# One core's chain of Hough convolution and Haar block: bank signals, variance ended by one operation, one relu, moved constants and fillers

## The chip, the cores and the metric

The program runs on all 8 cores of one Trainium2 chip. Each core has TensorE (PE; its weight loads are PEld), VectorE (DVE), ScalarE (ACT), GpSimd (POOL) and SyncE (SP, which issues most transfers here). The metric is the device time of the slowest core in microseconds (us), as the median of several executions.

## The reference, cut to what matters

Two layers follow each other on x of shape (8, 128, 32, 32). The first is a Hough layer with batch norms over the whole batch, the second a Haar wavelet block with spatial and channel gates.

```python
# layer 0
y   = conv1x1(x, W_to, b_to)                                   # 128 -> 32 channels
ht  = einsum('bcp,pq->bcq', relu(y), vote) / max(vote.sum(0), 1)
z   = relu(batchnorm(conv(ht, W_filt) + b_filt, gamma_f, beta_f))
iht = einsum('bcq,pq->bcp', z, vote) / 32
h2  = conv3x3(concatenate([y, iht]), W_cat) + b_cat            # 64 -> 32 channels
v   = x + conv1x1(h2, W_from, b_from)                          # 32 -> 128 channels
x1  = gamma * (v - mean(v)) * rsqrt(var(v) + 1e-5) + beta      # over batch and pixels
# layer 1, per image
wav   = haar_dwt(x1)
fused = relu(bn_eval(conv1x1(wav, fusion_w, fusion_b)))
sp    = conv7x7([mean_c(fused), max_c(fused)])
spat  = sigmoid(sp) * fused
mlp   = lambda p: ca_w2 @ relu(ca_w1 @ p)
ch    = sigmoid(mlp(mean_hw(spat)) + mlp(max_hw(spat)))
proj  = relu(bn_eval(conv1x1(ch * spat, proj_w, proj_b)))
out   = haar_idwt(proj) + x1
```

## The kernel before, in words

Every core computes layer 0 for all eight images, since its batch norms need the whole batch, and layer 1 for its own image (index `OWN` of X). Each engine has one written-out queue; the engines meet at semaphores. The order of the work is fixed by hand.

Until about 90 us a core loads x and the kept columns of the vote matrix, projects x to y, rounds the votes on ACT and DVE, multiplies with the votes (`hough`, L634), convolves along rho (`rho_conv`, L683), normalizes z and multiplies back (`back`, L772). Meanwhile ACT and DVE look at those parts of the votes that the products leave out. Between these pieces TensorE runs the half of the 3x3 convolution that reads y (`conv_step` with `pad`), and behind them the half that reads iht (`pad_i`).

The 3x3 convolution packs 16 small matmuls of 32x32 weights and 512 columns into each of its nine taps: row group j (0 to 3) holds image j of a group, column group q a quarter, and the sums of j build up in PSUM bank 4 + j. Within a tap the matmuls go bank by bank, j = 0 first. When the last tap is done, one semaphore, `h2_ps`, is raised once.

Then comes `tail`, written out once per engine:
- ACT evicts banks 4 and 6 (`h2_act`), DVE banks 5 and 7 (`h2_dve`), all four behind that one signal; TensorE makes v's product (L825) from h2, DVE adds it to X (L1358, eight times) with a sum per image, and ACT squares the deviations from a first estimate of the mean (L1072) with a sum each. TensorE fills its pauses with matmuls whose result nobody reads (`keep_clock`, L603).
- DVE adds the eight sums, and when the eighth sum of squares is there it makes the variance plus EPS in three operations (L1371 to L1373), ACT takes the root (L1075), DVE makes reciprocal, scale and shift (L1375 to L1377), and DVE (first half, L1380) and ACT (second half, L1077) apply them to X. Each small operation of DVE is linked: `link` raises a semaphore and lets DVE wait for it before the next.
- TensorE makes the fused map (L841), its sums and transposes, the spatial gate (L856); DVE the gated map and its mean and maximum; TensorE the channel MLP's first layer (L862), ACT two relus (L1094 with a scale of 1/256 for the mean, L1095), TensorE the second layer (L866), ACT a sigmoid, DVE the product; TensorE the projection (L871), ACT four band evictions (L1100), DVE and POOL the inverse wavelet, and two output transfers end the program.

`WARM_NORM` and `WARM_L1` are the numbers of fillers before the fused map and between the steps behind it. `fixed_norms` makes the constants of layer 1's two inference batch norms on DVE (13 small operations); it stands at the front of DVE's queue, ahead of the first relu of y. At the end of DVE's looks there is a pause until the convolution is done. A second path with the full vote matrix runs only if the looks find votes that the kept columns miss; it does not run with these inputs.

Of the kernel before, what the change touches and what calls it, by code (L numbers as in the profile page):

```python
# [13 lines left out]
ALU = mybir.AluOpType  # L14
ACT = mybir.ActivationFunctionType
# [7 lines left out]
NPIX = HH * WW  # L23
# [140 lines left out]
def slices_of(n):  # L164
# [6 lines left out]
WARM_START, WARM_RT, WARM_SPREAD, WARM_V, WARM_NORM, WARM_L1 = 4, 1, 1, 3, 11, (1, 1, 3, 1, 2)  # L171
# [36 lines left out]
TAIL = {"h2_ps": 1, "h2_act": 2, "h2_dve": 2, "yy_ps": 4, "v_sb": 8, "vshift": 1, "vsq": 8, "vvar_ok": 1,  # L208
        "vstd": 1, "xaff": 1, "x1_top": 1, "x1_bottom": 1, "fused_ps": 2,
        "fused_sb": 2, "sums_ps": 2, "fusedT_ps": 2, "sums_sb": 2, "max_sb": 2, "gate_ps": 1, "gates": 1, "spat": 1, "pooled": 1,  # L210
        "hid_ps": 1, "hid_sb": 2, "chm_ps": 1, "chm": 1, "chout": 1, "band_ps": 4, "bands": 4, "x_sums": 2, "x_halves": 1, "res_dve": 2, "res_pool": 2,
# [3 lines left out]
def due(name, n, run):  # L215

    return TAIL[name] * run + n

# [13 lines left out]
def hough_haar_program(nc, ins, out):  # L232
    ctx = ExitStack()
    with ctx:
# [80 lines left out]
        any_small = new("any_small", [128, 8])  # L315
        assert base[0] <= 229344, base[0]
# [17 lines left out]
        w2t = later("w2t", [8, C])  # L334
        assert lb[0] <= r_ring
# [203 lines left out]
        def _(pool):  # L539
# [20 lines left out]
            pool.memset(zw[:, B, 1:2], 0.0)  # L560
            pool.memset(ht4[:, 0, :, 0:ZSEG - SEG].bitcast(F32), 0.0).then_inc(sem("consts"), 1)
# [18 lines left out]
            pool.tensor_scalar(sa[:, 0, :, :], sa[:, 0, :, :], 1.0 / C, None, ALU.mult).then_inc(sem("sa_ok"), 1)  # L580

# [4 lines left out]
        def _(pe):  # L586
# [101 lines left out]
            def conv_step(part, image, tap):  # L688

                dy, dx = tap // 3, tap % 3  # L690
                for n in range(NQT * J):
                    j, q = n // NQT, n % NQT
                    g, h = q // 2, q % 2
                    mm = nc.tensor.matmul(bank[4 + j][CW * q:CW * q + CW, :], w3[CW * j:CW * j + CW, part, tap, :],  # L694
                                          image[CW * j:CW * j + CW, g, HP * h + dy:HP * h + dy + HP, dx:dx + WW],
                                          start=(part == 0 and tap == 0), stop=(part == 1 and tap == 8),
                                          tile_position=(CW * j, CW * q), skip_group_check=True)
                return mm
# [107 lines left out]
            for tap in range(9):  # L806
                mm = conv_step(1, pad_i, tap)
            mm.then_inc(sem("h2_ps"), 1)
# [3 lines left out]
            def tail(run):  # L812
# [51 lines left out]
                pe.wait_ge(sem("hid_sb"), due("hid_sb", 2, run))  # L864
                for m in range(2):
                    mm = nc.tensor.matmul(bank[2][:, 264:265], w2t[:, :], hid[:, m:m + 1], start=(m == 0), stop=(m == 1))  # L866
# [10 lines left out]
            with pe.If(flag != 0):  # L877
# [49 lines left out]
                for tap in range(9):  # L927
                    mm = conv_step(1, pad_i, tap)
                mm.then_inc(sem("h2_ps"), 1)
# [3 lines left out]
        def _(act):  # L933
# [124 lines left out]
            def h2_act(j, run):  # L1058
                act.wait_ge(sem("h2_ps"), due("h2_ps", 1, run))
                nc.scalar.activation(h2[:, j, :], bank[4 + j][:, :], ACT.Identity,  # L1060
                                     bias=vec[:, V_BCAT:V_BCAT + 1]).then_inc(sem("h2_act"), 1)

            def tail(run):
# [4 lines left out]
                for i in range(B):  # L1068
                    act.wait_ge(sem("v_sb"), due("v_sb", i + 1, run))
                    if i >= 2:  # L1070
                        act.wait_ge(sem("vsq"), due("vsq", i - 1, run))
                    nc.scalar.activation(devs[:, i % 2, :], v_of(i), ACT.Square,  # L1072
                                         bias=small[:, 20:21], accum_out=vsq[:, i:i + 1]).then_inc(sem("vsq"), 1)
                act.wait_ge(sem("vvar_ok"), due("vvar_ok", 1, run))
                nc.scalar.activation(small[:, 14:15], small[:, 13:14], ACT.Sqrt).then_inc(sem("vstd"), 1)  # L1075
                act.wait_ge(sem("xaff"), due("xaff", 1, run))
# [17 lines left out]
                nc.scalar.activation(hid[:, 0:1], bank[2][0:8, 256:257], ACT.Relu, scale=1.0 / NP2).then_inc(sem("hid_sb"), 1)  # L1094
                nc.scalar.activation(hid[:, 1:2], bank[2][0:8, 257:258], ACT.Relu).then_inc(sem("hid_sb"), 1)  # L1095
# [53 lines left out]
        def _(dve):  # L1149
# [61 lines left out]
            fixed_norms()  # L1211
# [129 lines left out]
            for _ in range(len(DVE_LOOKS) - len(DVE_BACK_LOOKS)):  # L1341
                look_at_pieces()

            def h2_dve(j, run):
                dve.wait_ge(sem("h2_ps"), due("h2_ps", 1, run))
# [3 lines left out]
            def tail(run):  # L1349
# [18 lines left out]
                link(V.tensor_tensor(small[:, 12:13], small[:, 12:13], small[:, 12:13], ALU.mult))  # L1368
                link(V.tensor_scalar(small[:, 18:19], small[:, 11:12], -1.0 / nv, None, ALU.mult))
                dve.wait_ge(sem("vsq"), due("vsq", B, run))  # L1370
                link(V.tensor_reduce(small[:, 15:16], vsq[:, :], AX.X, ALU.add))  # L1371
                link(V.scalar_tensor_tensor(small[:, 15:16], small[:, 15:16], 1.0 / nv, small[:, 12:13], ALU.mult, ALU.subtract))
                V.tensor_scalar(small[:, 13:14], small[:, 15:16], 0.0, EPS, ALU.max, ALU.add).then_inc(sem("vvar_ok"), 1)  # L1373
                dve.wait_ge(sem("vstd"), due("vstd", 1, run))
                link(V.reciprocal(small[:, 16:17], small[:, 14:15]))  # L1375
                link(V.tensor_tensor(small[:, 17:18], small[:, 16:17], vec[:, V_G:V_G + 1], ALU.mult))
                V.scalar_tensor_tensor(small[:, 19:20], small[:, 17:18], small[:, 18:19], vec[:, V_B:V_B + 1], ALU.mult, ALU.add) \  # L1377
                    .then_inc(sem("xaff"), 1)
                dve.wait_ge(sem("xaff"), due("xaff", 1, run))
# [158 lines left out]
```

## Time and profile before

| | |
|---|---|
| Runs | 124.06, 124.38, 124.85 us; median 124.38 |
| The profiled execution's own time | 125.12 us |
| Its span on the slowest core, core 7 | 123.3 us (the other cores 120.7 to 122.2) |
| Busy: PE, PEld, DVE, ACT, POOL | 106.9, 72.9, 63.1, 55.4, 18.4 us |
| Granted clock, mean of a core | 0.974 (core 7) to 0.990 |

The span goes from the first to the last instruction of a core. A busy engine is not a limit by itself: the chain of waits shows which engine's work ended last at each point, and the rows of time show how long one step waits for the other. Matmuls overlap each other, and their ends are worked out by the profiler; two records stand for each matmul of 4-byte floats.

### The profile page before, as it was taken

The numbers are of one execution on the slowest core, as the hardware profiler recorded it, in microseconds if no ns is written. First come the engines' busy times: TensorE is split into PE (matmuls) and PEld (weight loads), VectorE is DVE, ScalarE is ACT, GpSimd is POOL, SyncE is SP. The second block draws the span as 40 slices with busy tenths as digits, with TensorE's granted clock in tenths as the row PEclk, the third lists the DMA queues.
The fourth block names the chain that finished last, engine by engine and source line by source line (L and its number), as shares of the span: only waits on it lengthen the run. The fifth ranks groups of instructions, "written<-read, shape, count | busy, mean of one in ns | idle before, by whom it ended". The sixth has DMA issues, their size and how long they took to land.

```text
span 123.3 us, 2846 instructions; the slowest of 8 cores (120.7 to 123.3 us)
## 1 busy us (share of the span) xinstructions
PE 106.9 (87%) x1190; PEld 72.9 (59%) x1190; DVE 63.1 (51%) x145; ACT 55.4 (45%) x106; POOL 18.4 (15%) x47
## 2 busy tenths in 40 slices
PE   6788997869999999989999899999976889897900
PEld 3311386738699769634789789567622336775600
DVE  0003795978653273959934930600069996132570
ACT  0005484236562136348994700930046995921510
POOL 7400000000000000000000000010095000780580
PEclk9999999999999999999999999999999999999595
DMA  2999999999999469999999189400000000000004
GB/s 50 232 290 301 275 336 313 353 310 236 277 270 338 178 164 250 248 259 404 325 345 342 59 198 334 183 5 5 0 5 0 0 0 0 0 0 0 5 8 175
DMA packets 6872, 21.81 MB, mean 177 GB/s; under 512 B 1152, under 2 KB 1544, under 8 KB 6856
## 3 DMA queue, kind: packets, MB, share of 16 engines
q1 hardware_dynamic: 6424, 21.42, 56.6%
q8 instruction: 11, 0.18, 0.6%
q10 hardware_dynamic: 432, 0.16, 0.5%
q14 instruction: 5, 0.04, 0.1%
HBM read 21.06 MB, written 0.52 MB: 175 GB/s over the span
## 4 chain that ended last, share of the span: by engine, by line
PE 54%; DMA 12%; issue 8%; ACT 8%; DVE 8%; SPq 4%; POOL 3%; POOLq 1%; DVEq 0%
PE psum L694 14%; DMA raw<-votec 12%; PE psum L772 12%; PE psum L683 8%; PE psum L634 6%; SPq L482 4%; ACT devs L1072 3%; PE psum L758 2%; PE psum L841 2%; PE psum L647 2%; PE psum L594 2%; PE psum L856 1%; POOL lifted L449 1%; PE psum L603 1%; DVE zst L1229 1%
## 5 line engine op out<-in xcount | busy, mean ns | idle before, releaser
L683 PE MATMUL psum<-ht,w_rho_r 128*128 128x360 f32 (+1 forms) x72 | 13.0, 334 | 0.6 <-ACT ht L935 0.6
L634 PE MATMUL psum<-ring,rT 128*128 128x200 f32 (+3 forms) x96 | 12.5, 283 | 1.1 <-ACT ring L935 0.8
L683 PEld LDWEIGHTS psum<-ht,w_rho_r 128*128 128x128 f32 x72 | 11.9, 188 | 2.7 <-DVE w_rho_r L1270 1.0
L634 PEld LDWEIGHTS psum<-ring,rT 128*128 128x128 f32 x96 | 11.6, 190 | 1.5 <-issue 0.9
L603 PE MATMUL psum<-rT 128*128 128x512 f32 x34 | 10.8, 428 | 1.5 <-DVE X L1358 1.4
L566 POOL PARTITION_ALL_REDUCE inexact<-rest x1 | 0.5, 548 | 76.6 <-ACT image_piece L969 76.6
L694 PE MATMUL psum<-pad,w 32*32 32x512 f32 x288 | 11.0, 599 | 0.0
L594 PE MATMUL psum<-X,wto 128*32 128x512 f32 x32 | 9.0, 598 | 1.4 <-DMA X<-x 0.7
L1072 ACT ACTIVATE devs<-X,small 128x1024 f32<-128x1024 f32 x8 | 9.2, 1151 | 2.3 <-DVE small L1363 2.3
L694 PE MATMUL psum<-pad_i,w 32*32 32x512 f32 x288 | 10.1, 596 | 0.0
L1358 DVE SCALAR_TENSOR_TENSOR X<-psum,vec,X 128x1024 f32<-128x1024 f32 x8 | 9.8, 1280 | 0.6 <-PE psum L825 0.6
L772 PE MATMUL psum<-tiles_later,zT 120*128 120x128 f32 (+4 forms) x56 | 10.1, 334 | 0.0
L603 PEld LDWEIGHTS psum<-rT 128*128 128x128 f32 x34 | 5.9, 189 | 6.0 <-DVE X L1358 4.5
L772 PEld LDWEIGHTS psum<-tiles_later,zT 120*128 120x128 f32 x56 | 8.7, 189 | 0.9
L694 PEld LDWEIGHTS psum<-pad_i,w 32*32 32x32 f32 x288 | 6.5, 103 | 3.1 <-issue 0.3
L772 PE MATMUL psum<-tiles_first,zT 120*128 120x448 f32 (+1 forms) x32 | 7.5, 386 | 0.4 <-DVE zT L1323 0.4
L969 ACT ACTIVATE image_piece<-image_piece 128x1104 f32<-128x1104 f32 x7 | 7.8, 1129 | 0.0
L772 PEld LDWEIGHTS psum<-tiles_first,zT 120*128 120x128 f32 x32 | 5.9, 188 | 2.3 <-ACT zT L935 0.8
L998 ACT ACTIVATE z<-psum,vec 128x420 f32<-128x420 f32 x8 | 4.9, 612 | 5.1 <-PE psum L683 3.4
L603 PE MATMUL psum<-ones 128*128 128x384 f32 (+1 forms) x12 | 5.8, 620 | 1.0 <-POOL ones L540 1.0
L1346 DVE TENSOR_SCALAR h<-psum,vec 128x512 f32<-128x512 f32 x2 | 1.4, 747 | 9.7 <-PE psum L694 9.7
L594 PEld LDWEIGHTS psum<-X,wto 128*32 128x32 f32 x32 | 1.8, 109 | 7.6 <-issue 3.4
(166 smaller groups left out, 158.8 us busy)
## 6 DMA issues: line engine op xcount, KB each, us to landing
image_piece<-rest SPq DMA_DIRECT2D x9, 552.0 KB, 13.2
X<-x SPq DMA_DIRECT2D x8, 512.0 KB, 12.8
back_piece<-rest SPq DMA_DIRECT2D x4, 552.0 KB, 10.6
tiles_first_in<-votet SPq DMA_DIRECT2D x4, 450.0 KB, 12.2
tiles_later_in<-votet SPq DMA_DIRECT2D x2, 570.0 KB, 7.2
raw_piece<-rest SPq DMA_DIRECT2D x2, 552.0 KB, 11.3
tiles_later_in<-votet SPq DMA_DIRECT2D x2, 510.0 KB, 11.1
raw<-votec SPq DMA_DIRECT2D x2, 440.0 KB, 12.7
```

The lines of the kernel that those rows point to most:

```text
L482: sp.dma_start(o, i).then_inc(sem(name), 16)
L594: mm = nc.tensor.matmul(bank[Y_BANKS[h]][CW * j:CW * j + CW, :], wto[:, :], X[:, J * g + j, 512 * h:512 * h + 512], start=True, stop=True, ...
L603: nc.tensor.matmul(o, weights, data, start=True, stop=True)
L634: mm = nc.tensor.matmul(out_[:, :, a * TH:b * TH], rT[:, l, k, g, :], votes_of(ring, u, k).rearrange("p (t q) -> p t q", t=RB), start=(k = ...
L647: mm = nc.tensor.matmul(bank[SPREAD_BANKS[g][j]][CW * t:CW * t + CW, 0:SEG], ident[CW * j:CW * j + CW, CW * j:CW * j + CW], ht[CW * j:CW * ...
L683: mm = nc.tensor.matmul(o[:, c0:c0 + n], w_rho_r[:, wl, s, :], ht4[:, hl, b, ZSEG - n:ZSEG], start=first, stop=(s == 2 and hl == 1))
L694: mm = nc.tensor.matmul(bank[4 + j][CW * q:CW * q + CW, :], w3[CW * j:CW * j + CW, part, tap, :], image[CW * j:CW * j + CW, g, HP * h + dy ...
L772: return nc.tensor.matmul(bank[banks + r][:, a * UPIX:b * UPIX], zT[0:WROWS, g, n, l, t, :, :].rearrange("p j c -> p (j c)"), tiles_of(1, ...
L969: nc.scalar.activation(pieces[SLOTS[i]][:, :], pieces[SLOTS[i]][:, :], ACT.Abs, accum_out=rest[:, NCH + n:NCH + n + 1]).then_inc(sem("act_ ...
L998: nc.scalar.activation(z[:, b, :], bank[Z_BANKS[b]][:, 0:ZSEG], ACT.Identity, bias=vec[:, V_BFILT:V_BFILT + 1]).then_inc(sem("z_sb"), 1)
L1072: nc.scalar.activation(devs[:, i % 2, :], v_of(i), ACT.Square, bias=small[:, 20:21], accum_out=vsq[:, i:i + 1]).then_inc(sem("vsq"), 1)
L1358: V.scalar_tensor_tensor(v, psum[:, o:o + 2, :], vec[:, V_BFROM:V_BFROM + 1], v, ALU.add, ALU.add, accum_out=vsum[:, i:i + 1]).then_inc(se ...
```

## The change

1. `h2_ps` is raised four times, with the last matmul of each bank in the last tap, and each eviction waits for its own bank.
2. The sum of squares is kept as a sum, not a mean: `small[12]` is the shift of the mean times the root of 8192; the first seven sums of squares are added and that square is subtracted before the eighth is there; one operation with the eighth gives the variance times 8192 (at least zero), and the root's scale (1/8192) and bias (a new constant `eps`) do the rest. The product for the shift goes behind that operation, and the shift is made from the reciprocal directly, no longer linked behind the scale. `xaff` is now raised twice and waited for twice.
3. POOL makes a copy of the second MLP weight scaled by 1/256 (`w2_mean`); the mean's column uses it, so one relu without scale serves both columns.
4. `fixed_norms` goes from the front of DVE's queue to just before the evictions of h2.
5. `WARM_NORM` goes from 11 to 10, and the filler count behind the gate from 3 to 4.

```diff
-WARM_START, WARM_RT, WARM_SPREAD, WARM_V, WARM_NORM, WARM_L1 = 4, 1, 1, 3, 11, (1, 1, 3, 1, 2)
+WARM_START, WARM_RT, WARM_SPREAD, WARM_V, WARM_NORM, WARM_L1 = 4, 1, 1, 3, 10, (1, 1, 4, 1, 2)
...
+            pool.memset(eps[:, :], EPS)
             pool.memset(ht4[:, 0, :, 0:ZSEG - SEG].bitcast(F32), 0.0).then_inc(sem("consts"), 1)
...
             pool.tensor_scalar(sa[:, 0, :, :], sa[:, 0, :, :], 1.0 / C, None, ALU.mult).then_inc(sem("sa_ok"), 1)
+            pool.tensor_scalar(w2_mean[:, :], w2t[:, :], 1.0 / NP2, None, ALU.mult).then_inc(sem("w2_ok"), 1)
...
-            def conv_step(part, image, tap):
+            def conv_step(part, image, tap, last=False):
...
-                return mm
+                    if last and q == NQT - 1:
+                        mm.then_inc(sem("h2_ps"), 1)
...
             for tap in range(9):
-                mm = conv_step(1, pad_i, tap)
-            mm.then_inc(sem("h2_ps"), 1)
+                conv_step(1, pad_i, tap, last=tap == 8)
...
-                pe.wait_ge(sem("hid_sb"), due("hid_sb", 2, run))
+                pe.wait_ge(sem("w2_ok"), 1)
+                pe.wait_ge(sem("hid_sb"), due("hid_sb", 1, run))
                 for m in range(2):
-                    mm = nc.tensor.matmul(bank[2][:, 264:265], w2t[:, :], hid[:, m:m + 1], start=(m == 0), stop=(m == 1))
+                    mm = nc.tensor.matmul(bank[2][:, 264:265], (w2_mean, w2t)[m][:, :], hid[:, m:m + 1], start=(m == 0), stop=(m == 1))
...
             def h2_act(j, run):
-                act.wait_ge(sem("h2_ps"), due("h2_ps", 1, run))
+                act.wait_ge(sem("h2_ps"), due("h2_ps", j + 1, run))
...
+                act.wait_ge(sem("consts"), 1)
                 act.wait_ge(sem("vvar_ok"), due("vvar_ok", 1, run))
-                nc.scalar.activation(small[:, 14:15], small[:, 13:14], ACT.Sqrt).then_inc(sem("vstd"), 1)
-                act.wait_ge(sem("xaff"), due("xaff", 1, run))
+                nc.scalar.activation(small[:, 14:15], small[:, 13:14], ACT.Sqrt, scale=1.0 / (B * NPIX), bias=eps[:, 0:1]).then_inc(sem("vstd"), 1)
+                act.wait_ge(sem("xaff"), due("xaff", 2, run))
...
-                nc.scalar.activation(hid[:, 0:1], bank[2][0:8, 256:257], ACT.Relu, scale=1.0 / NP2).then_inc(sem("hid_sb"), 1)
-                nc.scalar.activation(hid[:, 1:2], bank[2][0:8, 257:258], ACT.Relu).then_inc(sem("hid_sb"), 1)
+                nc.scalar.activation(hid[:, :], bank[2][0:8, 256:258], ACT.Relu).then_inc(sem("hid_sb"), 1)
...
             fixed_norms_first()
-            fixed_norms()
...
             for _ in range(len(DVE_LOOKS) - len(DVE_BACK_LOOKS)):
                 look_at_pieces()
+            fixed_norms()
 
             def h2_dve(j, run):
-                dve.wait_ge(sem("h2_ps"), due("h2_ps", 1, run))
+                dve.wait_ge(sem("h2_ps"), due("h2_ps", j + 1, run))
...
-                link(V.tensor_tensor(small[:, 12:13], small[:, 12:13], small[:, 12:13], ALU.mult))
-                link(V.tensor_scalar(small[:, 18:19], small[:, 11:12], -1.0 / nv, None, ALU.mult))
+                link(V.tensor_scalar(small[:, 12:13], small[:, 12:13], nv ** 0.5, None, ALU.mult))
+                dve.wait_ge(sem("vsq"), due("vsq", B - 1, run))
+                link(V.tensor_reduce(small[:, 15:16], vsq[:, 0:B - 1], AX.X, ALU.add))
+                link(V.scalar_tensor_tensor(small[:, 15:16], small[:, 12:13], small[:, 12:13], small[:, 15:16], ALU.mult, ALU.subtract))
                 dve.wait_ge(sem("vsq"), due("vsq", B, run))
-                link(V.tensor_reduce(small[:, 15:16], vsq[:, :], AX.X, ALU.add))
-                link(V.scalar_tensor_tensor(small[:, 15:16], small[:, 15:16], 1.0 / nv, small[:, 12:13], ALU.mult, ALU.subtract))
-                V.tensor_scalar(small[:, 13:14], small[:, 15:16], 0.0, EPS, ALU.max, ALU.add).then_inc(sem("vvar_ok"), 1)
+
+                V.scalar_tensor_tensor(small[:, 13:14], vsq[:, B - 1:B], small[:, 15:16], small[:, 15:16], ALU.max, ALU.subtract) \
+                    .then_inc(sem("vvar_ok"), 1)
+                link(V.scalar_tensor_tensor(small[:, 18:19], small[:, 11:12], -1.0 / nv, vec[:, V_G:V_G + 1], ALU.mult, ALU.mult))
                 dve.wait_ge(sem("vstd"), due("vstd", 1, run))
                 link(V.reciprocal(small[:, 16:17], small[:, 14:15]))
-                link(V.tensor_tensor(small[:, 17:18], small[:, 16:17], vec[:, V_G:V_G + 1], ALU.mult))
-                V.scalar_tensor_tensor(small[:, 19:20], small[:, 17:18], small[:, 18:19], vec[:, V_B:V_B + 1], ALU.mult, ALU.add) \
+                V.tensor_tensor(small[:, 17:18], small[:, 16:17], vec[:, V_G:V_G + 1], ALU.mult).then_inc(sem("xaff"), 1)
+                V.scalar_tensor_tensor(small[:, 19:20], small[:, 16:17], small[:, 18:19], vec[:, V_B:V_B + 1], ALU.mult, ALU.add) \
                     .then_inc(sem("xaff"), 1)
-                dve.wait_ge(sem("xaff"), due("xaff", 1, run))
+                dve.wait_ge(sem("xaff"), due("xaff", 2, run))
```

## Rows read from the trace of the kernel before

**Rows 1.** The page: granted clock in 40 slices, and the chain by line.
```profile
PEclk9999999999999999999999999999999999999595
...
PE psum L694 14%; DMA raw<-votec 12%; PE psum L772 12%; PE psum L683 8%; PE psum L634 6%; SPq L482 4%; ACT devs L1072 3%; PE psum L758 2%; PE psum L841 2%; PE psum L647 2%; PE psum L594 2%; PE psum L856 1%; POOL lifted L449 1%; PE psum L603 1%; DVE zst L1229 1%
```
**Rows 2.** Timeline, core 7: start us, length us, engine, line, operation, tiles.
```profile
89.91 1.27 ACT L1060 ACTIVATE h<-psum,vec 128x512 f32<-128x512 f32 x2 [8.57 <-PE psum L694]
89.91 1.41 DVE L1346 TENSOR_SCALAR h<-psum,vec 128x512 f32<-128x512 f32 x2 [9.69 <-PE psum L694]
90.71 0.34 PEld L825 LDWEIGHTS psum<-h,wfrom 32*128 32x128 f32 x8 [1.75 <-issue]
90.74 2.00 PE L825 MATMUL psum<-h,wfrom 32*128 32x512 f32 x16 [0.87 <-ACT h L1060]
...
91.94 1.28 DVE L1358 SCALAR_TENSOR_TENSOR X<-psum,vec,X 128x1024 f32<-128x1024 f32 x1 [0.62 <-PE psum L825]
```
**Rows 3.** The same timeline on core 0.
```profile
88.14 1.26 ACT L1060 ACTIVATE h<-psum,vec 128x512 f32<-128x512 f32 x2 [8.57 <-PE psum L694]
...
111.65 2.00 PE L871 MATMUL psum<-chout,proj 128*128 128x256 f32 x8
...
118.00 0.36 ACTq L1105 DMA_DIRECT2D out<-res  x1
```
**Rows 4.** Windows of L694 on PE: from:to, length, busy (matmuls in flight), clock.
```profile
88.87:88.88 0.01, 0.01 (x14) 1.00 0.00 0
88.89:88.90 0.01, 0.01 (x13) 1.00 0.00 0
89.15:89.16 0.01, 0.01 (x8) 1.00 0.00 0
89.81:89.82 0.01, 0.01 (x4) 1.00 0.00 0
```
**Rows 5.** Timeline at the second spreading, core 7.
```profile
43.37 0.59 PE L647 MATMUL psum<-ht,ident 32*32 32x360 f32 x9
...
43.80 0.97 DVE L1219 TENSOR_TENSOR htm<-psum,total 128x360 f32<-128x360 f32 x2 [3.06 <-PE psum L647]
```
**Rows 6.** Timeline from the last square sum to the fusion, core 7.
```profile
102.94 0.18 ACT L1072 ACTIVATION_READ_ACCUMULATOR devs<-X,small 128x1 f32 x1
103.23 0.16 DVE L1371 TENSOR_REDUCE small<-vsq 128x1 f32<-128x8 f32 x1 [0.55 <-ACT devs L1072]
...
103.81 0.20 ACT L1075 ACTIVATE small<-small 128x1 f32<-128x1 f32 x1 [0.68 <-DVE small L1373]
104.04 0.16 DVE L1375 RECIPROCAL small<-small 128x1 f32<-128x1 f32 x1 [0.27 <-ACT small L1075]
...
104.44 0.22 DVE L1377 SCALAR_TENSOR_TENSOR small<-small,vec 128x1 f32<-128x1 f32 x1
...
104.69 0.55 DVE L1380 TENSOR_SCALAR X<-X,small 128x512 f32<-128x512 f32 x1
...
105.29 2.07 PE L841 MATMUL psum<-X,fus 128*128 128x128 f32 x16 [0.52 <-DVE X L1380]
```
**Rows 7.** The chain of waits in order of time, core 7.
```profile
103.16 0.02 DVEq L1370
```
**Rows 8.** Timeline of DVE at the start, core 7.
```profile
12.78 0.17 DVE L1188 TENSOR_SCALAR bn<-bn 128x4 f32<-128x4 f32 x1
12.86 0.17 DVE L1189 TENSOR_SCALAR bn<-bn 128x4 f32<-128x4 f32 x1
```
**Rows 9.** Timeline from the MLP to the output, core 7.
```profile
111.61 0.20 PE L862 MATMUL psum<-pool,w1t 128*8 128x2 f32 x2 [0.71 <-DVE pool L1397]
...
111.74 0.50 PE L603 MATMUL psum<-rT 128*128 128x512 f32 x1
...
113.42 3.68 PE L871 MATMUL psum<-chout,proj 128*128 128x256 f32 x8
...
120.15 0.35 ACTq L1105 DMA_DIRECT2D out<-res  x1
```

More of the change, by code:

```diff
@@ L205 @@
 assert sum(Y_SPREAD) + Y_FIRST + sum(Y_STATS) + Y_LAST + sum(Y_BACK) == 8
-TAIL = {"h2_ps": 1, "h2_act": 2, "h2_dve": 2, "yy_ps": 4, "v_sb": 8, "vshift": 1, "vsq": 8, "vvar_ok": 1,
-        "vstd": 1, "xaff": 1, "x1_top": 1, "x1_bottom": 1, "fused_ps": 2,
+TAIL = {"h2_ps": 4, "h2_act": 2, "h2_dve": 2, "yy_ps": 4, "v_sb": 8, "vshift": 1, "vsq": 8, "vvar_ok": 1,
+        "vstd": 1, "xaff": 2, "x1_top": 1, "x1_bottom": 1, "fused_ps": 2,
         "fused_sb": 2, "sums_ps": 2, "fusedT_ps": 2, "sums_sb": 2, "max_sb": 2, "gate_ps": 1, "gates": 1, "spat": 1, "pooled": 1,
-        "hid_ps": 1, "hid_sb": 2, "chm_ps": 1, "chm": 1, "chout": 1, "band_ps": 4, "bands": 4, "x_sums": 2, "x_halves": 1, "res_dve": 2, "res_pool": 2,
+        "hid_ps": 1, "hid_sb": 1, "chm_ps": 1, "chm": 1, "chout": 1, "band_ps": 4, "bands": 4, "x_sums": 2, "x_halves": 1, "res_dve": 2, "res_pool": 2,
         "lifted_dve": 2, "lifted_pool": 2, "mix_dve": 2, "mix_pool": 2}
@@ L315, in hough_haar_program @@
         any_small = new("any_small", [128, 8])
+        eps = new("eps", [128, 1])
         assert base[0] <= 229344, base[0]
@@ L334, in hough_haar_program @@
         w2t = later("w2t", [8, C])
+        w2_mean = later("w2_mean", [8, C])
         assert lb[0] <= r_ring
@@ L927, in _ @@
                 for tap in range(9):
-                    mm = conv_step(1, pad_i, tap)
-                mm.then_inc(sem("h2_ps"), 1)
+                    conv_step(1, pad_i, tap, last=tap == 8)
                 tail(1)
```

## Prediction

> **What bounds the kernel now.** I read the page's chain first. Up to about 20 us it is the load of the votes (12% of the span); from there to 90 us it is TensorE in its matmul groups, the two halves of the 3x3 convolution (L694, 14%) the largest, at the full granted clock until 114 us [rows 1]. So whatever is edited before 20 us or beside TensorE before 90 us sits off the path. The rest, from the convolution's end at 89.9 us to the output at 120.15, is a chain of short steps that hand on from engine to engine, and every step there counts in full; five of the six edits lie in it. From the start of the eviction at 89.91 to the projection matmuls at 113.42 are 23.51 us; on core 0 the same stretch also takes 23.51 (111.65 - 88.14) [rows 2, 3, 9]. Core 7 is the slowest because its earlier part is later and, by a little, because of its end. What the tail loses, every core loses.
>
> **1. A signal for each bank.** Now ACT and DVE start to evict the four banks together at 89.91, when the last matmul of the last tap is done; TensorE sits idle 0.87 us until the first eviction lets the 1x1 layer (L825) start at 90.74, and DVE adds the first v at 91.94 [rows 2]. What the new signals can give is read from the count of matmuls in flight in the last tap [rows 4]. A tap is 16 matmuls, bank by bank, and each runs in two passes, a record each. At 89.81 four are in flight: the second passes of bank 7. At 89.15 there are eight, one for each matmul of banks 6 and 7, so banks 4 and 5 are done. At 88.89 there are thirteen: four of bank 5, all that is left of banks 6 and 7, and none of bank 4. A slice of 0.01 earlier there are fourteen: bank 4 is finished at about 88.88. Bank 7 is at 89.87, just before the evictions start: 0.99 us between them.
> With its own signal ACT takes bank 4 at 88.92, and L825 can start at 89.75 instead of 90.74. By then the convolution has no new matmul to issue and only passes in flight that end within 0.12 us. DVE takes bank 5 at 89.18 and bank 7 at 89.91, so it is free at about 90.7, ahead of the first v at 91.94 - 0.99 = 90.95. ACT takes bank 6 near 89.84, and the second output of L825 is wanted only two additions of v (2.5 us) later. Gain 0.99. Bounds: 1.24 if TensorE were no limit (DVE free at 90.7 against 91.94), 0.85 if the 1x1 layer has to wait until the convolution has drained at 89.88 (start about 89.9 against 90.74). That early signals work at all is seen where the kernel has them already: the first product with the totals starts at 43.80 though the last of the 16 spreading matmuls is in flight until 43.96 [rows 5].
> The row for the weight loads of L825 shows eight loads done between 90.71 and 91.05, two for each group of 32 rows, while that group's first pass (started 90.74) is still running [rows 2]. The Trainium skill (TensorE: Matmul & The Clock Gate, section "Part 3: Packing small matmuls — row/col tiling") says that a weight load overlaps matmuls in flight only where they sit in other row groups; on that reading L825's last load would wait for bank 7 and the gain would be 0.85. The row speaks against it, and I keep 0.99.
>
> **2. Variance and affine.** From the end of the last square sum (102.94 + 0.18 = 103.12) to the affine on X (104.69) are 1.57 us: three one-column DVE operations, the root, reciprocal, two more [rows 6]. A linked operation costs 0.16 plus 0.04 for its link; one with a scalar from memory 0.22 (L1377). New: two of the three operations move ahead of the last sum. They and the changed scaling run from 102.33, end by about 103.0 and are covered by ACT's last square until 103.12; if that cover were gone they would cost their excess. Behind the sum stays one operation of 0.22. The product for the shift goes beside the root, which takes 0.20 and hides it. The shift no longer waits for the scale and can start 0.08 behind it, as two unlinked DVE operations do at the start (12.78, 12.86) [rows 8].
> Two steps get a second wait: the root (constants and variance) and the reciprocal (link and root). An operation behind two waits starts 0.10 after the later release (103.12 to 103.23, with a wait instruction of its own at 103.16), one behind a single wait 0.03 to 0.04 [rows 6, 7]. What queues behind the root's wait is only the affine, behind the reciprocal's only the scale and shift. New sum: 0.10 + 0.22 + 0.10 + 0.20 + 0.10 + 0.16 + 0.04 + 0.08 + 0.22 + 0.04 = 1.26. Gain 0.31; 0.45 if the second waits are free, 0.2 if the shift starts only when the scale has ended. The root's scale and bias are operands of the same operation; a per-partition bias already stands in the squares and evictions, so no cost.
>
> **3. One relu, scaled weights.** TensorE's filler from 111.74 is in flight until 112.24 [rows 9], past the end of both relus: one relu less (about 0.07, the spacing of two unlinked operations) ends behind that cover, and so does TensorE's added wait for the scaled weights, behind which only this matmul, two fillers and the projection stand. I take 0, with 0.07 either way. POOL's scaling of 8x128 stands behind that of sa and ahead of the halving of x, which waits for the affine anyway; the one-column clear of eps stands ahead of the signal for the constants, in the stretch that the vote load bounds. Both cost nothing, or their own length where that cover is gone.
>
> **4. Norm constants moved.** Thirteen DVE operations of about 0.16, 2.2 us with their links, leave the front, where they end at 13.03 [rows 8]. The path there is the vote load [rows 1], so the gain is 0 to 0.1. They go into DVE's 9.7 us idle ahead of the eviction [rows 2]; past that cover they would delay h2 by up to 2.2. ACT needs their result only behind the fusion matmuls, and no DMA moves.
>
> **5. Fillers.** Ten instead of eleven end about 0.23 earlier, where TensorE idles 0.52 before the fusion matmuls [rows 6]; since the affine comes only 0.31 earlier, the idle time stays at about 0.44. The fourth one after the gate shortens the 0.71 idle before L862 [rows 9] to about 0.5. It matters because the granted clock falls to half (1.2 of 2.4 GHz) there: on core 7 the projection's eight matmuls take 3.68, on core 0 at full clock 2.00; from their start to the last output DMA it is 6.73 against 6.35, as the additions behind them take most of it back [rows 1, 3, 9]. A fall that goes away is worth 0.38 on such a core; as some cores fall there and some do not, I take 0.2, about half, with bounds 0 and 0.38.
>
> **Sum.** 0.99 + 0.31 + 0 + 0 + 0.2 = 1.50 us. The profiled execution took 125.12 (span 123.3 and 1.8 around it), 0.7 above the median of 124.38, and would become 123.6; the median becomes 122.9, 1.2% faster. About 1% (1.24 us) is what a measurement of this kernel can tell from no change.
>
> **Rivals.**
> - The 1x1 layer waits for the drain and the clock still falls: 0.85 + 0.31 = 1.16, 123.2, no difference by the 1% rule. For it: nothing in the tail runs a 128-column load beside the convolution yet. Against it: [rows 2]. By the rule of the Trainium skill on weight loads (TensorE: Matmul & The Clock Gate) this is how it would go.
> - The change doesn't do what it says: the banks' signals come together at the end, or the early evictions are of no use. Gain 0.31, 124.1. Against it: [rows 4, 5].
> - Everything at its best: 1.24 + 0.45 + 0.38 = 2.1, 122.3.
> - Slower: the clock. If with ten fillers the granted clock already falls in the pause before the fusion matmuls, the fusion and gate stage runs at half speed as the projection does now: 3.68 - 2.00 = 1.7 us, and these matmuls are all on the path. 124.38 - 1.3 + 1.7 = 124.8. It decides as soon as that pause gets longer than now; by the sums above it gets shorter, and on this core the clock does not fall before the projection.
>
> **Chances.** Forecast 0.60 (its own range 122.5 to 123.3, nine tenths of it beyond 1%), drain 0.17, signals useless 0.12, best 0.07, clock 0.04. The range 122.2 to 123.9 holds all but the useless signals and the clock, 0.16. Faster by over 1%: 0.54 + 0.07 = 0.61; slower by over 1% only if the clock falls for longer than priced, 0.03; within 1% 0.36.
>
> **What will show it.** ACT's first eviction should start about 1 us before the last matmul of the convolution ends, L825 right at that end, with TensorE's 0.87 us idle nearly gone, and the stretch from the last matmul's end to the first v should fall from 2.07 to about 1.08. From the last square sum to the affine 1.26 instead of 1.57, with one DVE operation between sum and root. The MLP's second load should not move against its filler. The granted clock between gate and projection tells term 5. I am wrong if L825 starts late although bank 4 is evicted, if the waits in the affine chain eat its gain, or if a core falls to half clock earlier.

## The result and the profile after

The changed kernel takes 123.39 us (median of 10 executions, 122.61 to 131.82; the longest, in which one die ran at a lower clock, stays out of the comparison) against 124.35 for the kernel before on the same chip: ratio 0.9917 [0.9892, 0.9942], 1.03 us faster [0.72, 1.34]; ratio and interval compare means, so they differ a little from the quotient of the medians. Run once more in a later batch it took 123.02 against 124.57: 0.9872 [0.9836, 0.9909], 1.59 us. So the sign is as forecast. The size is 0.8% or 1.3%, where 1.2% (1.50 us, 122.9) was forecast; by the 1% bound the first comparison is "no difference", which the forecast held less likely than "faster".

The time is that of the slowest of eight cores, and that core is mostly chosen before the first totals of the votes are taken, at 21.7 to 23.5 us, in the stretch that waits for the vote load. From there to the end of the convolution 15 of the 16 cores of the two profiles need 66.1 to 66.4 us (one, before, 66.7); the convolution's end itself lies anywhere from 87.8 to 89.9 before and from 88.3 to 89.4 after. The experiments therefore also use the mean of the eight spans of an execution, which scatters less: in the later batch it falls from 121.63 to 120.32, by 1.31 +- 0.08 (standard error).

First the eviction, as [rows 2]: the timeline of the changed kernel, core 7 (the numbers of the lines have moved: L1064 and L1350 evict, L698 is the convolution, L829 the 1x1 layer, L1362 adds v).
```profile
88.34 0.69 ACT L1064 ACTIVATE h<-psum,vec 128x512 f32<-128x512 f32 x1 [7.57 <-PE psum L698]
88.60 1.50 DVE L1350 TENSOR_SCALAR h<-psum,vec 128x512 f32<-128x512 f32 x2 [6.89 <-PE psum L698]
89.22 0.31 PEld L829 LDWEIGHTS psum<-h,wfrom 32*128 32x128 f32 x8 [0.84 <-issue]
89.22 2.17 PE L829 MATMUL psum<-h,wfrom 32*128 32x512 f32 x16
89.26 0.69 ACT L1064 ACTIVATE h<-psum,vec 128x512 f32<-128x512 f32 x1 [0.23 <-PE psum L698]
...
90.43 1.28 DVE L1362 SCALAR_TENSOR_TENSOR X<-psum,vec,X 128x1024 f32<-128x1024 f32 x1 [0.33 <-PE psum L829]
```
And the windows of the convolution's matmuls in flight at its end, same core, as [rows 4]:
```profile
88.32:88.33 0.01, 0.01 (x12) 1.00 0.00 0
...
89.20:89.21 0.01, 0.01 (x6) 1.00 0.00 0
89.22:89.23 0.01, 0.01 (x5) 1.00 0.00 0
89.24:89.25 0.01, 0.01 (x4) 1.00 0.00 0
89.26:89.27 0.01, 0.01 (x2) 1.00 0.00 0
...
89.30:89.31 0.01, 0.00 (x0) 1.00 0.00 0
```
The convolution ends at 89.30. ACT starts on bank 4 at 88.34, 0.95 ahead of that, when twelve matmuls are left (four for each of banks 5 to 7); before, it started 0.04 behind the end. The 1x1 layer's row has lost its idle time (0.87 before), and the first v starts 1.14 behind the convolution's end, where it was 2.07 (91.94 - 89.87, [rows 2, 4]). That is 0.93 gained, on all eight cores alike.

Then from the last square sum to the fusion matmuls (L845), same timeline, as [rows 6]:
```profile
101.21 0.22 DVE L1375 SCALAR_TENSOR_TENSOR small<-small 128x1 f32<-128x1 f32 x1
101.44 0.19 ACT L1076 ACTIVATION_READ_ACCUMULATOR devs<-X,small 128x1 f32 x1
101.73 0.22 DVE L1378 SCALAR_TENSOR_TENSOR small<-vsq,small 128x1 f32<-128x1 f32 x1 [0.30 <-ACT devs L1076]
101.86 0.15 DVE L1380 SCALAR_TENSOR_TENSOR small<-small,vec 128x1 f32<-128x1 f32 x1
102.04 0.30 ACT L1080 ACTIVATE small<-small,eps 128x1 f32<-128x1 f32 x1 [0.42 <-DVE small L1378]
102.44 0.17 DVE L1382 RECIPROCAL small<-small 128x1 f32<-128x1 f32 x1 [0.42 <-ACT small L1080]
102.64 0.16 DVE L1383 TENSOR_TENSOR small<-small,vec 128x1 f32<-128x1 f32 x1
102.72 0.21 DVE L1384 SCALAR_TENSOR_TENSOR small<-small,vec 128x1 f32<-128x1 f32 x1
102.96 0.55 DVE L1387 TENSOR_SCALAR X<-X,small 128x512 f32<-128x512 f32 x1
...
103.56 2.06 PE L845 MATMUL psum<-X,fus 128*128 128x128 f32 x16 [0.54 <-DVE X L1387]
```
One DVE operation stands between the sum (ready at 101.63) and the root, as planned; the shift runs 0.08 behind the scale, as forecast. From the sum to the affine it is 1.34 before rounding; it was 1.56, and 1.26 was forecast. The root is the surprise: 0.30 instead of the 0.20 of [rows 6]. TensorE's idle time ahead of the fusion is 0.54; it was 0.52, and 0.44 was forecast, so it grew a little instead of shrinking, since the affine gained less than the filler taken away.

Last, from the MLP (L866, L871) to the output, as [rows 9], and the page's row of granted clock, as [rows 1]:
```profile
109.89 0.20 PE L866 MATMUL psum<-pool,w1t 128*8 128x2 f32 x2 [0.47 <-DVE pool L1404]
...
110.01 0.50 PE L607 MATMUL psum<-rT 128*128 128x512 f32 x1
110.12 0.16 ACT L1099 ACTIVATE hid<-psum 8x2 f32<-8x2 f32 x1 [1.21 <-PE psum L866]
110.44 0.38 PE L871 MATMUL psum<-hid,w_mean 8*128 8x1 f32 x2
...
111.69 1.99 PE L876 MATMUL psum<-chout,proj 128*128 128x256 f32 x8
...
117.31 0.35 SPq L537 DMA_DIRECT2D out<-res  x1
118.04 0.35 ACTq L1109 DMA_DIRECT2D out<-res  x1
```
```profile
PEclk9999999999999999999999999999999999999965
```
The single relu ends at 110.28, and the second layer starts at 110.44, 0.55 behind the first; before it started at 112.17, 0.56 behind the first, though there the second relu ended 0.44 behind the first layer's start and the single one now ends 0.39 behind it. So the filler, in flight until 110.51, covers the relu in both kernels. The projection runs at full clock, 1.99 on all eight cores; before, four of eight fell to half clock there. From its start to the last output DMA are 6.35 (before 6.73 on core 7). From the convolution's end to that DMA all eight cores need 28.73 to 28.75; before, the four that kept their clock needed 29.89 to 29.91. The steps of the tail have thus become about 1.16 shorter, which is 0.93 and 0.22 within 0.01.

### The profile page after: what moved, and what is told of

The parts are those of the page before. It is cut to its first block, busy times and chain, and to the rows that moved or that the text cites. A ratio compares the mean times of both kernels' runs of the same rounds, so it can differ in the third digit from the quotient of the medians.

```text
span 120.7 us, 2851 instructions; the slowest of 8 cores (119.6 to 120.7 us)
## 1 busy us (share of the span) xinstructions
PE 106.4 (88%) x1190; PEld 72.2 (60%) x1190; DVE 63.0 (52%) x145; ACT 55.4 (46%) x105; POOL 19.0 (16%) x49
## 4 chain that ended last, share of the span: by engine, by line
PE 54%; DMA 12%; issue 8%; DVE 8%; ACT 7%; SPq 5%; POOL 3%; POOLq 1%; DVEq 0%; ACTq 0%
PE psum L698 14%; DMA raw<-votec 12%; PE psum L777 12%; PE psum L687 8%; PE psum L638 5%; SPq L484 5%; ACT devs L1076 3%; PE psum L763 2%; PE psum L845 2%; PE psum L651 2%; PE psum L598 2%; PE psum L860 1%; PE psum L607 1%; DVE zst L1232 1%; ACT ht L939 1%
## 5 line engine op out<-in xcount | busy, mean ns | idle before, releaser
L698 PE MATMUL psum<-pad,w 32*32 32x512 f32 x288 | 11.0, 599 | 0.0
L698 PE MATMUL psum<-pad_i,w 32*32 32x512 f32 x288 | 10.1, 596 | 0.0
L1362 DVE SCALAR_TENSOR_TENSOR X<-psum,vec,X 128x1024 f32<-128x1024 f32 x8 | 9.8, 1279 | 0.3 <-PE psum L829 0.3
L698 PEld LDWEIGHTS psum<-pad_i,w 32*32 32x32 f32 x288 | 6.5, 103 | 3.1 <-issue 0.3
L607 PE MATMUL psum<-ones 128*128 128x384 f32 (+1 forms) x12 | 6.8, 714 | 1.0 <-POOL ones L542 1.0
L1326 DVE TENSOR_TENSOR zT<-psum,zT 120x512 fp32r<-120x512 f32 x6 | 4.0, 686 | 4.1 <-ACT zT L939 4.1
```

The source lines that it names most:

```text
L607: nc.tensor.matmul(o, weights, data, start=True, stop=True)
L1326: V.tensor_tensor(zT[0:WROWS, m // NWIN, m % NWIN, 1, :, :, :], src, zT[0:WROWS, m // NWIN, m % NWIN, 0, :, :, :].bitcast(F32), ALU.subtra ...
L1362: V.scalar_tensor_tensor(v, psum[:, o:o + 2, :], vec[:, V_BFROM:V_BFROM + 1], v, ALU.add, ALU.add, accum_out=vsum[:, i:i + 1]).then_inc(se ...
```

## The experiments

The theory: the gain is the earlier eviction, 0.93, plus what the affine chain keeps, 0.22; the relu, the weights and the moved constants are hidden; the fillers change the clock in the projection and little else. The rivals: that the signals do nothing by themselves, that the constants' move gives or costs something, and that the clock gives 0.2 or more. Ten runs follow; "kernel 6" below is the kernel of run 6. "Mean span" is the change of the mean of eight spans against the kernel before of the same batch, with its standard error; "half clock" counts cores whose projection took over 3 us in the profiled execution.

| kernel | us | before | ratio [95%] | mean span | conv. end to v | sum to affine | half clock |
|---|---|---|---|---|---|---|---|
| one signal | 124.0 | 124.27 | 0.9994 [0.9966, 1.0021] | -0.37 +- 0.05 | 2.07 | 1.34 | 0 |
| signals alone | 123.57 | 124.27 | 0.9935 [0.9903, 0.9967] | -0.84 +- 0.08 | 1.14 | 1.56 | 2 |
| constants alone | 124.36 | 124.27 | 1.0008 [0.9983, 1.0033] | +0.01 +- 0.09 | 2.07 | 1.56 | 5 |
| old variance | 123.42 | 124.27 | 0.9923 [0.9895, 0.9951] | -0.84 +- 0.09 | 1.14 | 1.56 | 0 |
| old fillers | 123.45 | 124.57 | 0.9909 [0.9876, 0.9943] | -1.21 +- 0.07 | 1.14 | 1.34 | 1 |
| root's scale only | 122.85 | 124.57 | 0.9857 [0.9821, 0.9893] | -1.42 +- 0.07 | 1.14 | 1.18 | 0 |
| one wait | 123.0 | 124.57 | 0.9875 [0.9838, 0.9912] | -1.47 +- 0.07 | 1.14 | 1.12 | 0 |
| all parts again | 123.02 | 124.57 | 0.9872 [0.9836, 0.9909] | -1.31 +- 0.08 | 1.14 | 1.34 | 0 |
| fillers alone | 124.89 | 124.74 | 1.0001 [0.9969, 1.0033] | +0.06 +- 0.07 | 2.07 | 1.56 | 0 |
| no MLP filler | 123.14 | 124.74 | 0.9853 [0.9802, 0.9904] | -1.60 +- 0.10 | 1.14 | 1.12 | 0 |

**1. One signal.** The changed kernel with the one signal of before for all four banks.
```diff
-        "h2_ps": 4
+        "h2_ps": 1
...
-                    if last and q == NQT - 1:
-                        mm.then_inc(sem("h2_ps"), 1)
+                return mm
...
-                act.wait_ge(sem("h2_ps"), due("h2_ps", j + 1, run))
+                act.wait_ge(sem("h2_ps"), due("h2_ps", 1, run))
```


> The changed kernel with only the bank signals undone (one signal at the end of the last tap). Theory (the tail's gain is 0.93 us from the signals, 0.22 from the variance, 0 from the relu, the rest from the clock): from the convolution's last matmul to the first addition of v 2.07 us instead of 1.14, span of the tail 0.93 longer than in the changed kernel, time about 0.3 us (0.2 plus what the clock gives) below the kernel before, ratio 0.997. Rival A (the signals are hidden by something later): the tail is no longer than in the changed kernel, ratio 0.991.

The wait is back, and by the ratio, 0.9994, no gain is left that can be told from nothing. Its timeline (core 5) reads as [rows 2] did, 0.87 idle included:
```profile
89.25 1.27 ACT L1065 ACTIVATE h<-psum,vec 128x512 f32<-128x512 f32 x2 [8.56 <-PE psum L698]
...
90.08 2.00 PE L829 MATMUL psum<-h,wfrom 32*128 32x512 f32 x16 [0.87 <-ACT h L1065]
...
91.28 1.28 DVE L1363 SCALAR_TENSOR_TENSOR X<-psum,vec,X 128x1024 f32<-128x1024 f32 x1 [0.62 <-PE psum L829]
```
By the mean span the other edits together are worth 0.37, with 0.22 from the affine chain and some 0.1 from the clock expected.

**2. Signals alone.** The kernel before with the signals, the inverse of the diff above.


> The kernel before with only the bank signals added. Theory: from the convolution's last matmul to the first addition of v 1.14 us instead of 2.07, everything behind it as before (1.56 us from the last square sum to the affine; half clock in the projection on some cores), ratio 0.9925 (0.93 of 124.4 us). Rival A: ratio 0.998 or above.

1.14 from the convolution's end to v, on every core, and 0.84 less in the mean span: the first rival is out. Cores 0 and 7 still fall to half clock in the projection (3.56 and 3.61).

**3. Constants alone.**
```diff
             fixed_norms_first()
-            fixed_norms()
...
                 look_at_pieces()
+            fixed_norms()
```


> The kernel before with only the batch norm constants moved from the front of DVE's queue to its pause before the evictions. Theory: the operations lie in the pause, the tail is unchanged, the front is set by the vote load; ratio 1.000, within 0.2%. Rival B (the measured gain is smaller than the tail's gain because the front became later by some 0.3 us): ratio 1.0025, and on the median of the cores the eviction starts 0.3 us later than before.

No change (1.0008, mean span +0.01). Rival B's 0.3 us at the front lies inside the interval of the ratio, but three standard errors from the mean span. The median of the eight convolution ends did come 0.3 later here than in the profile before (88.9 against 88.6); in kernel 2, which leaves the constants in place, it came as late (88.9), so that is the scatter of the front. DVE's timeline on its slowest core, core 4, shows the thirteen operations in their new place (the first and the last stand here) and the eviction that they must not delay:
```profile
80.30 0.16 DVE L1177 RECIPROCAL bn<-bn 128x1 f32<-128x1 f32 x1
...
82.28 0.16 DVE L1189 TENSOR_SCALAR bn<-bn 128x4 f32<-128x4 f32 x1
90.08 1.41 DVE L1346 TENSOR_SCALAR h<-psum,vec 128x512 f32<-128x512 f32 x2 [7.63 <-PE psum L694]
```
They end at 82.44 and leave 7.63 us idle: that time is far from used up.

**4. Old variance.** The changed kernel with the variance, root and shift of before.
```diff
-                V.scalar_tensor_tensor(small[:, 13:14], vsq[:, B - 1:B], small[:, 15:16], small[:, 15:16], ALU.max, ALU.subtract)
+                link(V.tensor_reduce(small[:, 15:16], vsq[:, :], AX.X, ALU.add))
+                link(V.scalar_tensor_tensor(small[:, 15:16], small[:, 15:16], 1.0 / nv, small[:, 12:13], ALU.mult, ALU.subtract))
+                V.tensor_scalar(small[:, 13:14], small[:, 15:16], 0.0, EPS, ALU.max, ALU.add)
...
-                nc.scalar.activation(small[:, 14:15], small[:, 13:14], ACT.Sqrt, scale=1.0 / (B * NPIX), bias=eps[:, 0:1])
+                nc.scalar.activation(small[:, 14:15], small[:, 13:14], ACT.Sqrt)
```


> The changed kernel with the variance and affine steps of the kernel before (root without scale and bias, three operations behind the last sum, linked shift). Theory: from the last square sum to the affine 1.56 us instead of 1.34, root 0.20 instead of 0.30, everything else as in the changed kernel; ratio against the kernel before 0.993 instead of 0.991. Rival C (the stretch is worth nothing, since what follows waits for something else): the fusion matmuls start as early after the last sum as in the changed kernel.

The stretch is 1.56 again and the root 0.20; the trace thus gives the new variance 0.22. It goes through to the end: from the convolution's end to the last output DMA the cores need 28.96 to 28.98, against 28.73 to 28.75 for the changed kernel, so rival C is out. The ratio, 0.9923, can't be told from that of the whole change in the first comparison (0.9917). By the mean span it loses more, 0.84 against 1.31 in another batch; a difference of 0.47 +- 0.12 is twice what the trace shows. The rest doesn't lie in these steps; what it is stays open.

**5. Old fillers.** The changed kernel with eleven fillers ahead of the fusion and three behind the gate.
```diff
-WARM_START, WARM_RT, WARM_SPREAD, WARM_V, WARM_NORM, WARM_L1 = 4, 1, 1, 3, 10, (1, 1, 4, 1, 2)
+WARM_START, WARM_RT, WARM_SPREAD, WARM_V, WARM_NORM, WARM_L1 = 4, 1, 1, 3, 11, (1, 1, 3, 1, 2)
```


> The changed kernel with the filler counts of the kernel before (eleven before the fusion, three behind the gate). Theory: no step of the tail moves at full clock; some of the eight cores (three to five) fall to half clock before or in the projection, where in the changed kernel none does, and such a core ends up to 0.4 us later; ratio against the kernel before 0.993 instead of 0.991. Rival D (the fall hangs on where the projection lies in time, not on the filler): no core falls, time as in the changed kernel. Rival E (it is chance): both kernels show falls in later profiles.

Core 2 alone falls; its timeline (the projection and the last DMA) and its windows on PE (length, busy and matmuls, granted clock) show it:
```profile
111.59 3.25 PE L876 MATMUL psum<-chout,proj 128*128 128x256 f32 x8
...
117.58 0.35 SPq L537 DMA_DIRECT2D out<-res  x1
117.89 0.35 ACTq L1109 DMA_DIRECT2D out<-res  x1
```
```profile
111.00:112.00 1.00, 1.00 (x4) 1.00 0.00 0
112.00:113.00 1.00, 1.00 (x5) 0.58 0.00 0
113.00:114.00 1.00, 1.00 (x4) 0.50 0.05 16
```
The clock falls to its half level (1.2 of 2.4 GHz) about 0.6 us into the projection, which takes 3.25 instead of 1.99. ACT's output DMA is issued 6.30 behind the projection's start, no later than on a core that keeps its clock (118.04 - 111.69 = 6.35); but SP's comes 5.99 behind it instead of 5.62, and the span ends 9.6 behind it (121.2 - 111.59) instead of 9.0 (120.7 - 111.69). The mean span is 0.10 +- 0.08 above that of all parts.

**6. Root's scale only.** EPS is added on DVE ahead of the last sum, so the root needs no bias and no wait for the constants.
```diff
+                link(V.tensor_scalar(small[:, 22:23], small[:, 15:16], -nv * EPS, None, ALU.add))
                 dve.wait_ge(sem("vsq"), due("vsq", B, run))
...
-                act.wait_ge(sem("consts"), 1)
-                nc.scalar.activation(small[:, 14:15], small[:, 13:14], ACT.Sqrt, scale=1.0 / (B * NPIX), bias=eps[:, 0:1])
+                nc.scalar.activation(small[:, 14:15], small[:, 13:14], ACT.Sqrt, scale=1.0 / (B * NPIX))
```


> The changed kernel with EPS added on DVE ahead of the last square sum, so that the root has a scale but no bias and no wait for the constants. Theory (the root's 0.30 us comes from its bias operand, and its second wait costs 0.07): root 0.20 us, starting 0.04 instead of 0.10 after the variance; from the last square sum to the affine 1.18 us instead of 1.34. Rival F (the scale costs it): the root still takes 0.30, gain 0.06 from the wait alone. In time 0.15 us, at the edge of what can be told.

Timeline, core 6:
```profile
101.95 0.18 ACT L1076 ACTIVATION_READ_ACCUMULATOR devs<-X,small 128x1 f32 x1
101.98 0.15 DVE L1375 TENSOR_SCALAR small<-small 128x1 f32<-128x1 f32 x1
102.24 0.22 DVE L1378 SCALAR_TENSOR_TENSOR small<-vsq,small 128x1 f32<-128x1 f32 x1
...
102.49 0.20 ACT L1079 ACTIVATE small<-small 128x1 f32<-128x1 f32 x1 [0.35 <-DVE small L1378]
102.79 0.17 DVE L1382 RECIPROCAL small<-small 128x1 f32<-128x1 f32 x1 [0.27 <-ACT small L1079]
```
The root is back at 0.20 with its scale kept, so the bias from memory is what costs 0.10. It starts 0.36 behind the sum instead of 0.42. Wait and bias went together here, but a bias by itself doesn't delay the start: ACT's eviction, which has one and waits for one signal, starts 0.04 behind the end of its bank's last matmul (88.30 to 88.34 in the changed kernel, core 7). So the 0.06 goes to the second wait. The added operation ends at 102.13, just as the sum is ready: the cover is used up to the last 0.01. From sum to affine 1.18, the fastest kernel of its batch by the median (122.85).

**7. One wait.** Kernel 6 with a semaphore of its own for the shift's product, so that the reciprocal waits for the root alone.
```diff
-                link(V.scalar_tensor_tensor(small[:, 18:19], small[:, 11:12], -1.0 / nv, vec[:, V_G:V_G + 1], ALU.mult, ALU.mult))
+                V.scalar_tensor_tensor(small[:, 18:19], small[:, 11:12], -1.0 / nv, vec[:, V_G:V_G + 1], ALU.mult, ALU.mult) \
+                    .then_inc(sem("vshift_g"), 1)
...
+                dve.wait_ge(sem("vshift_g"), run + 1)
                 V.scalar_tensor_tensor(small[:, 19:20], small[:, 16:17], small[:, 18:19], vec[:, V_B:V_B + 1], ALU.mult, ALU.add)
```


> As the run before, and the wait for the shift's product is taken from the reciprocal to the shift, so that the reciprocal waits for the root alone. Theory: reciprocal 0.03 instead of 0.10 us after the root; from the last square sum to the affine 1.11 us; with the signals the tail is 1.4 us shorter than before at full clock, ratio 0.988 to 0.990. Rival G (the second wait is free where its semaphore is long there): the reciprocal still starts 0.10 after the root.

Timeline, core 4:
```profile
102.22 0.20 ACT L1079 ACTIVATE small<-small 128x1 f32<-128x1 f32 x1 [0.36 <-DVE small L1378]
102.46 0.16 DVE L1383 RECIPROCAL small<-small 128x1 f32<-128x1 f32 x1 [0.20 <-ACT small L1079]
```
The reciprocal follows the root by 0.03, where it is 0.10 in kernel 6 and in the changed kernel; sum to affine 1.12. The moved wait, now ahead of the shift, costs nothing: the shift still starts 0.08 behind the scale, while the scale is at work. In the median (123.0 against 122.85) a gain of 0.07 can't be seen.

**8. All parts again**, in the batch of 5 to 7, to compare with.


> The changed kernel again, on the same chip as the three before. Theory: ratio 0.9905 (1.15 us at full clock plus 0 to 0.3 from cores that no longer fall); no core at half clock before the projection is done. Rival E: some cores fall here too.

0.9872; no core at half clock. By the mean spans of this batch, 0.11 to kernel 6 and 0.16 to kernel 7 (+- 0.1), in line with the 0.16 and 0.22 of their traces.

**9. Fillers alone.** The kernel before with the fillers of the change (the diff of 5, the other way).


> The kernel before with the fillers of the change alone: ten instead of eleven ahead of the fusion, four instead of three behind the gate. Theory: the fourth filler keeps TensorE's clock up through the MLP, so no core is at half clock in the projection (1.99 us on all eight, where before 4 of 8 took 3.3 to 3.7), the stretch from the first projection matmul to the last output DMA is 6.35 on every core, and nothing else in the tail moves (2.07, 1.56, 0.56). The tail's median over the cores, 32.80 before, becomes about 32.6; the time falls by 0 to 0.4, about 0.2 us, so 0.997 to 1.000. Rival: the fall of the clock in the projection depends on the rest of the tail too (earlier arrival, shorter chain), and then some of the eight cores fall here as well, and the time does not change.

Timeline, core 0:
```profile
105.94 2.06 PE L841 MATMUL psum<-X,fus 128*128 128x128 f32 x16 [0.78 <-DVE X L1380]
...
112.26 0.20 PE L862 MATMUL psum<-pool,w1t 128*8 128x2 f32 x2 [0.48 <-DVE pool L1397]
...
114.07 1.99 PE L871 MATMUL psum<-chout,proj 128*128 128x256 f32 x8
```
No core falls, so the fillers do what the theory says without any other edit. That it is the fourth behind the gate is argued: every kernel run with four of them has ten ahead of the fusion, and every one with three has eleven. But neither the median (1.0001) nor the mean span (+0.06 +- 0.07) moves, though the time from the convolution's end to the end of the span, as the median over the cores, goes from 32.80 to 32.68. The longer idle time ahead of the fusion, 0.78 here and 0.52 before, brings no fall either.

**10. No MLP filler.** Kernel 7 without the filler between the MLP's layers.
```diff
-(1, 1, 4, 1, 2)
+(1, 1, 4, 0, 2)
```


> The shortest affine chain (no constants behind the root, reciprocal behind the root alone) and no filler between the two layers of the channel MLP. Theory: that filler, in flight until 0.63 us after the first layer's start, hides the relu, so what the single relu saved shows only without it: first to second layer 0.45 to 0.52 instead of 0.56, a gain of 0.04 to 0.1, if the granted clock stays up. With the affine at 1.12 the tail's median would be about 31.2 and the time about 1.75 below before, ratio 0.986. Rival: without this filler the clock falls in the projection on some cores, their projection takes 3.2 to 3.7 and the tail grows by up to 0.38 on them, so nothing is won or up to 0.3 lost against the same kernel with the filler.

Timeline, core 0 (the relu, the second layer, the projection):
```profile
110.46 0.16 ACT L1098 ACTIVATE hid<-psum 8x2 f32<-8x2 f32 x1 [1.21 <-PE psum L866]
...
110.76 0.35 PE L871 MATMUL psum<-hid,w_mean 8*128 8x1 f32 x2 [0.34 <-ACT hid L1098]
...
111.98 1.99 PE L876 MATMUL psum<-chout,proj 128*128 128x256 f32 x8
```
The clock stays up on all cores. The second layer now waits for the relu, and comes 0.54 behind the first instead of 0.56: the expected 0.04 to 0.1 was too much. Behind it another 0.03 is gained. The median over the cores of the time from the convolution's end to the end of the span is 31.20, the shortest of all (changed kernel: 31.39), and the mean span falls by 1.60. Ratio 0.9853, not to be told from kernels 6 and 7.

## Why the prediction was right or wrong

- **Signals, 0.99 forecast: 0.93 measured.** The mechanism held and the size was off by 0.06. The eviction starts 0.95 ahead of the convolution's end, which is the forecast 0.99 against 0.04 behind it before. What missed is the next hand-over: the forecast let the 1x1 layer follow the start of ACT's eviction by 0.83, as in [rows 2], but it took 0.88 (88.34 to 89.22). Its first load came 0.88 behind the eviction's start, against 0.80 before. The first pass to v is 1.20 before and 1.21 after. The rival of the drain is out all the same: passes of the convolution were in flight until 89.30. The Trainium skill (TensorE: Matmul & The Clock Gate, "Part 3: Packing small matmuls — row/col tiling") says that a weight load overlaps matmuls in flight only in other row groups; the same section also lets a load go ahead into the background weight buffer. The traces don't bear out the first rule alone. The plainest sight of that are the layer's own loads: the second four start from 89.33 on, while the first pass of each group, started from 89.22 on, runs until 89.92. The convolution's last passes say less: the four of bank 7 all sit in row group 3, one in each column group, so the loads for groups 0 and 1 at 89.22 and 89.23 meet no pass of their own group. Only the fourth load, by the program's order that of group 3, starts (89.24) while passes of its group are in flight, for 0.05 us by ends that the profiler works out. What made the load late by 0.08 wasn't tried and stays open.
- **Variance and affine, 0.31 forecast: 0.22 measured.** The failed step is "The root's scale and bias are operands of the same operation; a per-partition bias already stands in the squares and evictions, so no cost". That other operations pay for such an operand already doesn't make it free for this one: 0.30 against 0.20, and kernel 6 shows that it is the bias. The Trainium skill has this price (ScalarE: Activation LUTs, "What ACT_TABLE_LOAD costs": each 128x1 pointer operand adds about 93 ns), and the trace agrees with 0.10. The rest of the working holds: 0.10 behind the sum, one operation of 0.22, 0.10 for the reciprocal's two waits, the shift 0.08 behind the scale. The price of a second wait (0.07 more on DVE, 0.06 on ACT) was measured by taking each away; the forecast had both in its sum.
- **Relu, weights, constants: 0 forecast, 0 measured.** The filler hid the relu (0.55 to 0.56 between the layers in both kernels). Taking the filler away gains 0.02 at that place with one relu; two relus without the filler were not run.
- **Clock, 0.2 forecast (0 to 0.38): some 0.1 by estimate, and not seen in the times.** That the new fillers keep the clock up was right: in the profiled executions no core of 64 is at half clock in the projection with four fillers behind the gate, 12 of 32 are with three. What a fall costs on the average was about right too, though by another road than forecast: from the projection's start to the end of the span the fallen cores of a kernel take on the mean 0.26 to 0.59 more than its others (means of 9.29 to 9.66 against 9.03 to 9.14; single fallen cores 9.02 to 9.97), through SP's DMA more than through ACT's. What missed is "about half": in the profiled executions a mean clock of 0.978 or less went with a fall in the projection on 12 of 13 cores, and every other core was at 0.979 or more. Taken over all executions, 19 to 24% of the cores of the kernel before are below 0.979, and the core that ends last in 27 to 44% of the executions; of the kernels with four fillers it is 5 of 536 cores. Some 0.4 us by these shares is an estimate of 0.1 in the mean span and of 0.11 to 0.18 at most in the time. Kernel 5 measured 0.10 +- 0.08 in the mean span, kernel 9 -0.06 +- 0.07. The rival of a slower kernel was to set in when the pause ahead of the fusion gets longer; it did get longer (0.54, and 0.78 in kernel 9), and the clock didn't fall.
- **Sum.** 0.93 + 0.22 + 0 + 0 + 0.1 makes 1.25, near the 1.31 +- 0.08 of the mean spans; the first two terms are read from the traces, the last is the estimate above. The whole is 0.25 below the forecast, by three terms that all missed to the same side: 0.06, 0.09 and 0.1. The two comparisons, 1.03 and 1.59, have intervals that overlap, and the scatter of the slowest core is enough to explain the difference; that the second lies near the forecast 1.50 is chance.

## What to carry to other kernels

Let the last tile of a long accumulation signal bank by bank if the next engine needs one bank only: the eviction moves ahead of the end by what the remaining banks take, and the gain is read from the count of matmuls in flight. In a chain of one-column operations price every operand from memory and every second wait by itself (here 0.10 on ACT, and 0.06 to 0.07), and move both ahead of the last input. Price a fall of the clock at the end of the path behind it, and by how often it strikes the core that ends last.

## What the runs showed of the hardware

- ACT's one-column root takes 0.20 us with an immediate scale, 0.30 with a bias from memory; the scale adds nothing (kernel 6).
- A DVE operation with a second wait starts 0.10 behind the later signal instead of 0.03 (kernels 6 and 7); ACT's root started 0.06 earlier once its second wait, met long ago, was gone: a wait that is already met is not free where the engine stands idle for the other one. Ahead of the shift, behind an operation still at work, it cost nothing (kernel 7).
- With three fillers behind the gate and eleven ahead of the fusion, which leave TensorE 0.71 us idle ahead of the MLP, the clock fell to its half level in the projection, some 2 us later, on 12 of 32 cores; with four and ten (0.48 us idle) on none of 64. A longer idle time ahead of the fusion (0.78 against 0.52) and one in the MLP (0.34) brought no fall.
